# Row sums of |m| in a two-layer graph and expert kernel: from VectorE and GpSimd additions to four-column-group matmuls, with the zero rows written chunk by chunk

## What was changed

The sums are taken by PE. ScalarE writes |m| of a block into one of eight buffers. For each four blocks PE runs four matmuls with a stationary operand of ones, 128 rows by 32 columns; block i of the four writes PSUM partitions 32i to 32i+31 of bank d1, over all 40 blocks of the chunk. Operands are f32. At the chunk's end ScalarE copies the bank to SBUF and four small matmuls against 1/32 add the four groups of partitions. GpSimd and VectorE make no more additions. Bank u1 is not used by the shared expert in this loop any more: its four parts take turns in u0. The zero rows of a chunk are written while that chunk is aggregated (8 transfers, and the last tile's in chunk 0), still by ScalarE. Some buffers of the table that follows the loop share memory with others.

```diff
+ABS_BUFS = 8
+GROUPS = P // 32
...
-    mabs = sb("mabs", [P, 2, CW])
-    absum = sb("absum", [P, CW])
+    mabs = sb("mabs", [P, ABS_BUFS, CW])
...
+    absum = term
+    passed = aggf[:, 0:TILES * E].rearrange("p (t e) -> p t e", e=E)
+    shifted = aggf[:, CW - TILES * E:].rearrange("p (t e) -> p t e", e=E)
+    over_limit = aggf[:, TILES * E:TILES * E + E * CH].rearrange("p (e c) -> p e c", e=E)
...
-    ones = sb("ones", [P, 1])
-    ones_row = sb("ones_row", [1, P])
+    ones = sb("ones", [P, P])
+    groups = sb("groups", [P, 1])
+    ones_row = ones[0:1, :]
...
-    def adds_on_vector(k, b):
-
-        if isinstance(k, int) and k < DEFER:
-            return b % 2 == 0 if k else b % 4 == 0
-        return b % 2 == 1 and A_AT["scatter"] <= b + 2 < A_AT["scatter"] + 2 * TB
-
-    def add_abs(eng, k, b):
-
-        wait(eng, abs_made, k * NB + b + 1)
-        wait(eng, abs_added, k * (NB - 1) + b - 1)
-        eng.tensor_tensor(absum[:], mabs[:, b % 2, :], absum[:], ALU.add).then_inc(abs_added, 1)
...
-            wait(pe, ffn_gelu, j * HID[0] + hb - 1)
-            at, u = slice(hb * P, (hb + 1) * P), ubank[hb % 2]
+            wait(pe, ffn_gelu, j * HID[0] + hb)
+            at, u = slice(hb * P, (hb + 1) * P), ubank[0]
...
+                if agg and s >= 6 and s % GROUPS == 2:
+                    add_abs(k, s // GROUPS - 1)
+                if mid and s == 3:
                     j = k - 1
-                    wait(pe, abs_added, k * (NB - 1))
+                    wait(pe, abs_copied, k)
                     wait(pe, posn_read, j)
                     for t in range(TB):
-                        last = pe.matmul(misc[:, t:t + 1], absum[:, t * P:(t + 1) * P], ones[:],
+                        last = pe.matmul(misc[:, t:t + 1], absum[:, t * P:(t + 1) * P], groups[:],
                                          start=True, stop=True)
                     last.then_inc(rowsum_made, 1)
...
+        def add_abs(k, g):
+
+            wait(pe, abs_made, k * NB + (g + 1) * GROUPS)
+            if g == 0:
+                wait(pe, abs_copied, k)
+            for i in range(GROUPS):
+                last = pe.matmul(dbank[1][32 * i:32 * i + 32, :], ones[:, 0:32], mabs[:, (g * GROUPS + i) % ABS_BUFS, :],
+                                 start=g == 0, stop=g == NB // GROUPS - 1)
+            last.then_inc(abs_added, 1)
+
...
+            if t == 1 and hb == 0:
+                pe.wait_ge(abs_copied, CH)
...
-        def null_rows(i):
-
-            act.wait_ge(nulls_set, 1)
+        def null_rows(k, e):
+
+
             nulls = yo[:].rearrange("p y t d -> p (y t d)")[:, 0:TB * ROW]
-            if i < CH:
-                for e in range(E):
-                    at = e * REGION + i * TILE
-                    act.dma_start(rows_dram[at:at + TILE, :].rearrange("(p q) d -> p (q d)", p=P), nulls
-                                  ).then_inc(rows_nulled[min(i, 2)], 16)
+            done = rows_nulled[min(k, 2) if isinstance(k, int) else 2]
+            if e == 0:
+                act.wait_ge(nulls_set, 1)
+                if not isinstance(k, int):
+                    wait(act, done, 16 * E * (k - 2))
+                    carry(act, act_carried)
+            if isinstance(k, int):
+                at = LAST_ROW if e == E else e * REGION + k * TILE
+                to = rows_dram[at:at + TILE, :]
             else:
-                act.dma_start(rows_dram[LAST_ROW:, :].rearrange("(p q) d -> p (q d)", p=P), nulls
-                              ).then_inc(rows_nulled[min(i, 2)], 16)
+                to = rows_dram[bass.ds(k * TILE + e * REGION, TILE), :]
+            act.dma_start(to.rearrange("(p q) d -> p (q d)", p=P), nulls).then_inc(done, 16)
...
-                    if s >= 8 and s % 3 == 2 and (s - 8) // 3 <= CH:
-                        null_rows((s - 8) // 3)
...
+                if agg and s >= 6 and s % 4 == 2 and (s - 6) // 4 <= (E if isinstance(k, int) and k == 0 else E - 1):
+                    null_rows(k, (s - 6) // 4)
                 if mid and s == A_AT["aggregate"]:
                     wait(act, SA["agg_blocks"], k * NB)
                     wait(act, SA["agg_turned"], j)
                     act.copy(aggf[:], abank[:]).then_inc(SA["aggf_made"], 1)
+                if mid and s == 1:
+                    wait(act, abs_added, k * (NB // GROUPS))
+                    wait(act, rowsum_made, j)
+                    act.copy(absum[:], dbank[1][:]).then_inc(abs_copied, 1)
                 if run_ffn and s in A_AT["up"]:
                     i, hb = k - 2, A_AT["up"].index(s)
                     wait(act, ffn_up, i * HID[0] + hb + 1)
                     wait(act, ffn_down, i * HID[0] + (1 if hb >= H_BUFS else 0))
-                    act.activation(h[:, hb % H_BUFS, :], ubank[hb % 2][:], ACT.Gelu, bias=b1[:, hb:hb + 1]
+                    act.activation(h[:, hb % H_BUFS, :], ubank[0][:], ACT.Gelu, bias=b1[:, hb:hb + 1]
                                    ).then_inc(ffn_gelu, 1)
                 if agg and 1 <= s <= NB:
                     b = s - 1
                     wait(act, m_made, k * NB + b + 1)
-                    if b == 0:
-                        wait(act, rowsum_made, k)
-                    else:
-                        wait(act, abs_added, k * (NB - 1) + max(b - 2, 0))
-                    act.activation(mabs[:, b % 2, :] if b else absum[:], m[:, b % M_BUFS, :], ACT.Abs
-                                   ).then_inc(abs_made, 1)
+                    if b % GROUPS == 0:
+                        wait(act, abs_added, k * (NB // GROUPS) + b // GROUPS + 1 - ABS_BUFS // GROUPS)
+                    act.activation(mabs[:, b % ABS_BUFS, :], m[:, b % M_BUFS, :], ACT.Abs).then_inc(abs_made, 1)
...
-                if agg and 3 <= s < NB + 2 and adds_on_vector(k, s - 2):
-                    add_abs(dve, k, s - 2)
...
-                if mid and s == 2:
+                if mid and s == 4:
...
+        def scatter_rows(layer, g, i):
 
             t, c = divmod(i, 2)
             if i == 0:
                 wait(pool, row_doubled, g + 1)
                 wait(pool, idx_made, g + 1)
                 wait(pool, weights_made, g + 1)
-                if isinstance(g, int) and g < 2:
-                    pool.wait_ge(rows_nulled[g], 16 * E)
-                elif isinstance(g, int):
-                    pool.wait_ge(rows_nulled[2], 16 * (E * (CH - 2) + 1))
+                if layer == 0 and isinstance(g, int) and g < 2:
+                    pool.wait_ge(rows_nulled[g], 16 * (1 + E if g == 0 else E))
+                elif layer == 0:
+                    wait(pool, rows_nulled[2], 16 * E * (g - 1))
...
-                if agg and 3 <= s < NB + 2 and not adds_on_vector(k, s - 2):
-                    add_abs(pool, k, s - 2)
```

More of the change, by code:

```diff
@@ L193, in bass_two_layer_gnn_moe_kernel @@
     inner = sb("inner", [P, TB])
-    over_limit = sb("over_limit", [P, E, CH])
     ntile = sb("ntile", [P, E])
@@ L197, in bass_two_layer_gnn_moe_kernel @@
     shift = sb("shift", [P, 2, E])
-    passed = sb("passed", [P, TILES, E])
-    shifted = sb("shifted", [P, TILES, E])
     tile_e = sb("tile_e", [P, TILES])
@@ L203, in bass_two_layer_gnn_moe_kernel @@
     table = sb("table", [P, 2, 2, TILES], U32)
-    drop = sb("drop", [P, 2, TILES, TB])
+    drop = sb("drop", [P, TILES, TB])
     ids = sb("ids", [P, YO_BUFS, TB], U32)
@@ L238, in bass_two_layer_gnn_moe_kernel @@
     dve_carried, pool_carried, sp_carried = sem("dve_carried"), sem("pool_carried"), sem("sp_carried")
+    act_carried = sem("act_carried")
     setup_chain, setup_rstd = sem("setup_chain"), sem("setup_rstd")
@@ L244, in bass_two_layer_gnn_moe_kernel @@
     late_read, edges_read, redge_chain = sem("late_read"), sem("edges_read"), sem("redge_chain")
+    abs_copied = sem("abs_copied")
     graph_weights_landed, h0_landed = sem("graph_weights_landed"), sem("h0_landed")
@@ L556, in shared_down @@
                 for t in range(TB):
-                    pe.matmul(dbank[0][:, t * P:(t + 1) * P], ones_row[:], b2rows[0:1, 0, :], start=t == 0, stop=False,
+                    pe.matmul(dbank[0][:, t * P:(t + 1) * P], ones_row, b2rows[0:1, 0, :], start=t == 0, stop=False,
                               skip_group_check=True)
@@ L626, in a_iteration @@
                     turn_b2()
-                if mid and s == 1:
+                if agg and s >= 6 and s % GROUPS == 2:
+                    add_abs(k, s // GROUPS - 1)
+                if mid and s == 3:
                     j = k - 1
-                    wait(pe, abs_added, k * (NB - 1))
+                    wait(pe, abs_copied, k)
                     wait(pe, posn_read, j)
                     for t in range(TB):
-                        last = pe.matmul(misc[:, t:t + 1], absum[:, t * P:(t + 1) * P], ones[:],
+                        last = pe.matmul(misc[:, t:t + 1], absum[:, t * P:(t + 1) * P], groups[:],
                                          start=True, stop=True)
@@ L1108, in make_table @@
```

(30 more changed lines are left out.)

## What the kernel has to compute

```python
def _L0_gnn_ref(input, A, h0, y):              # N = 5000, F = 128, 16 classes
    adj = A * (y @ y.T)
    row_l1 = jnp.maximum(jnp.sum(jnp.abs(adj), axis=1, keepdims=True), EPS)
    adj = adj / row_l1
    support = adj @ input
    return (1.0 - AL) * support + AL * h0
...
x = x + _L0_gnn_ref(_layernorm(x), adj, L0_gnn_h0, L0_gnn_y)
x = x + _L0_ffn_ref(_layernorm(x), ...)        # shared expert (hidden 512) + top 2 of 8 experts
x = x + _L1_gnn_ref(_layernorm(x), adj, adj, ...)   # also sum_j adj[i,j] * adj[j,i]
x = x + _L1_ffn_ref(_layernorm(x), ...)        # top 2 of 8 experts (hidden 256)
```

## Baseline

| what | value |
|---|---|
| time, median of 3 runs | 1938.49 us (1930.33 to 1942.17) |
| profiled execution: time, span | 1940.99 us, 1939.2 us |
| PE, DVE, ACT, POOL busy over the span | 72%, 67%, 33%, 52% |
| additions into absum: POOL | 330, 458.9 us, mean 1391 ns |
| additions into absum: DVE | 60, median 688 ns |
| PE matmuls agg<-m,xn (two instructions for a block) | 800, 483.6 us |
| products of adjacency and transpose on DVE, L1260 | 320, 320.0 us, mean 1002 ns, median 687 ns |
| mean granted TensorE clock | 0.862 |
| first m to last product of the first loop | about 16 us to 1040 us |

### One profiled run, no edit

The page is one execution under the profiler, slowest core; times in us unless marked ns, Lnnn a source line. Parts: engine busy times, 40 slices in busy tenths (PEclk is TensorE's granted clock), DMA queues, the critical chain, the costliest instruction groups (busy, mean ns, idle before and its releaser), DMA issues. The chain is left out here.

```text
span 1939.2 us, 23686 instructions
## 1 busy us (share of the span) xinstructions
PE 1403.7 (72%) x5510; PEld 882.1 (45%) x5510; DVE 1306.6 (67%) x3129; ACT 638.0 (33%) x1048; POOL 1008.4 (52%) x820
## 2 busy tenths in 40 slices
PE   4565677767676766767676799976999999836762
PEld 1232333333243333333334587862666666636662
DVE  6536598989899898979896222228777777733324
ACT  2213333223232232323222244431555555412321
POOL 4423566656656565656554254552355555546663
PEclk9777788979888787878887799998999999958876
DMA  9985679776767676767765355527888988624544
GB/s 315 390 301 150 243 284 310 275 288 256 285 241 290 233 293 251 268 248 277 270 246 225 133 178 168 178 90 260 285 303 295 308 304 294 209 80 143 154 143 176
DMA packets 132323, 467.32 MB, mean 241 GB/s; under 512 B 21759, under 2 KB 34082, under 8 KB 96258
## 3 DMA queue, kind: packets, MB, share of 16 engines
q1 hardware_dynamic: 90064, 405.42, 59.0%
q10 hardware_dynamic: 29330, 37.07, 5.8%
q0 software_dynamic: 12832, 23.81, 3.5%
HBM read 411.93 MB, written 59.51 MB: 243 GB/s over the span
## 5 line engine op out<-in xcount | busy, mean ns | idle before, releaser
L323 POOL TENSOR_TENSOR absum<-mabs,absum 128x512 f32<-128x512 f32 x330 | 458.9, 1391 | 380.6 <-ACT mabs L877 321.0
L621 PE MATMUL agg<-m,xn 128*128 128x512 f32 x800 | 483.6, 691 | 36.8 <-DVE m L1237 36.8
L605 PE MATMUL s<-ymov,ysta 128*128 (+1 forms) x400 | 270.9, 681 | 304.2 <-DVE m L1237 284.4
L877 ACT ACTIVATE mabs<-m 128x512 f32<-128x512 f32 x390 | 243.7, 630 | 627.6 <-DVE m L1237 399.6
L1237 DVE TENSOR_TENSOR m<-s,ring 128x512 f32<-128x512 f32 x400 | 272.5, 684 | 83.6 <-issue 39.8
L605 PEld LDWEIGHTS s<-ymov,ysta 128*128 128x128 f32 x400 | 88.3, 221 | 528.0 <-DVE m L1237 468.5
L1260 DVE CUSTOM_DVE_ANT_0 junk<-ring 128x512 bf16<-128x512 f32 x320 | 320.0, 1002 | 12.3 <-DMA ring<-in_adj_out 12.1
L1472 POOL DMA_INDIRECT y_scratch<-yo,ids x216 | 213.0, 986 | 209.1 <-DVE yo L1151 131.0
L1463 POOL DMA_INDIRECT rows_scratch<-xrow,idx x160 | 199.8, 1249 | 122.3 <-issue 65.8
L621 PEld LDWEIGHTS agg<-m,xn 128*128 128x128 f32 x800 | 176.0, 222 | 109.2 <-DVE m L1237 50.8
L678 PE MATMUL d<-wb,h 128*128 128x128 f32 x1296 | 178.0, 291 | 41.2 <-ACT h L905 41.2
(11 more groups left out here) (189 smaller groups left out, 1940.6 us busy)
## 6 DMA issues: line engine op xcount, KB each, us to landing
ring<-in_adj_in SPq DMA_DIRECT2D x200, 1024.0 KB, 5.1
ring<-in_adj_out SPq DMA_DIRECT2D x80, 1024.0 KB
wb<-blob_scratch SPq DMA_DIRECT2D x27, 834.0 KB
rows_scratch<-yo ACTq DMA_DIRECT2D x81, 260.0 KB, 7.8
ring<-in_adj_in SPq DMA_DIRECT2D x80, 256.0 KB
ring<-in_adj_out SPq DMA_DIRECT2D x80, 256.0 KB
xt<-rows_scratch SPq DMA_DIRECT2D x54, 260.0 KB
wb<-blob_scratch SPq DMA_DIRECT2D x27, 449.0 KB
```

Source lines behind the costliest of these rows:

```text
L323: eng.tensor_tensor(absum[:], mabs[:, b % 2, :], absum[:], ALU.add).then_inc(abs_added, 1)
L605: pe.matmul(sbank[s % 2][:], ysta[:, s * P:(s + 1) * P], ymov[:, k % 2, :], start=True, stop=True).then_inc(s_made, 1)
L621: pe.matmul(abank[:], xn[:, b, :], m[:, b % M_BUFS, :], start=b == 0, stop=b == NB - 1).then_inc(S["agg_blocks"], 1)
L877: act.activation(mabs[:, b % 2, :] if b else absum[:], m[:, b % M_BUFS, :], ACT.Abs).then_inc(abs_made, 1)
```

## On the chip

Change in run time: -7.9%.

The kernel went from 1935.09 us (median of 4 runs, 1930.33 to 1942.17) to 1781.45 us (4 runs, 1780.3 to 1788.56). The ratio is 0.921, 95% interval 0.917 to 0.925. The forecast was 1855 us with a range of 1760 to 1960.

A forecast was written before the change was run, and what follows sets the result against it. The prediction took VectorE to set the pace of later first-loop chunks, with PE the limit afterwards. From 1938 us it took 48 for eight later chunks and 35 for chunks 0 and 1: 1855 us, range 1760 to 1960.

The forecast's parts named there:

- VectorE's relief: Later first-loop chunks: without GpSimd's additions products give back 13 us, other operations some 7, own additions about 3; VectorE about 65.
- what the new matmuls cost PE: Later first-loop chunks: 40 more f32 matmuls add 14 to 34 us of PE; likeliest chunk about 95 us, 48 us saved.
- overlap by halves only: Later chunks: column groups follow in order, four blocks cost 3.4 us, 34 us a chunk; the chunk stays near 100 us.
- the price of one f32 matmul: PE in the first loop: two instructions of 680 ns make one f32 matmul, so 1.36 us at this clock.
- the side-by-side case: Later chunks: four column groups run wholly side by side, 14 us a chunk; PE stands at 85, chunk about 88 us.
- The floor of about 84 us from the transfers: Later chunks: DMA engines at 0.77 of 101 us, plus 2.1 MB of zero rows, come near 84 us.
- Chunks 0 and 1: First two chunks: 21 MB of zero rows fill 56 us of DMA and delay chunk 1; spreading them saves some 35 us.
- The way to the other side: First loop: column groups do not overlap, PE about 112 us a chunk, about 2005 us; slower by over 1% got 0.24.

## Looking back

### Why the prediction was right in direction and too small in size

**The main cause.** Of the 160 us between the two profiled executions, 102 come from chunks 2 to 9 (101.2 to 88.4 us each), where VectorE set the pace and GpSimd's additions stretched its operations. With the sums on PE and the zero rows left in chunk 0, the kernel took 1813.1 us, 0.933 of the kernel before; the zero rows moved alone gave 0.992.

How the additions cost time is shown for the larger part. With the zero rows written chunk by chunk and the additions left, chunks 3 to 9 took 102.6 us each; with the additions gone too they took 88.7, so 13.9 us is what the sums' move saves there. With 35 GpSimd additions a chunk put back in these chunks, read by nobody and waited for by nobody, a chunk took 96.7 us and VectorE's product of two SBUF operands 937 ns instead of 684. That accounts for 8.0 of the 13.9 us. Another 2.8 us is what VectorE's own four additions of a chunk took (0.69 us each), which the change also removed; no run tests them alone. About 3 us is left. The longer additions of the kernel before (1403 ns on average, against 1154 of the ones put back) and the waits for the |m| buffers are possible sources, both untested.

**VectorE's relief was forecast well.** The prediction put its work in a later chunk at 65 us instead of 87.5; it was 67 (on average over the later chunks 91 before and 67 after). It took the stretch of the products (1005 against 684 ns) for contention with GpSimd in SBUF, and the additions that nobody reads show just that. The Trainium skill, "SBUF — State Buffer", summary of rules for kernel authors, says that when VectorE has two SBUF inputs while GpSimd's operation reads SBUF, the second one to issue is blocked fully until the first is done; the trace agrees: a product that began with a 1.04 us addition took 1.57 us, and the multiplication with one operand in PSUM was untouched at 684 ns.

**The term that failed: what the new matmuls cost PE.** The prediction weighed 14 us a chunk (four column groups wholly side by side) against 34 us (overlap by halves only), took a value between the two as the likeliest, and got a chunk of 95 us and 48 us saved. Measured: 11 us of PE time, a chunk of 88.4 us, 102 us saved. Three errors lie in it.

First, four column groups do run side by side: eight instructions took 1.06 us in four column groups and 3.62 us when all went to one, and that kernel took 1905.5 us instead of 1781.5. The Trainium skill, "TensorE: Matmul & The Clock Gate", Part 3 on packing small matmuls, has 2.38 times for three column groups in its table; for four, with f32 operands, these traces show 3.4 times.

Second, the price of one f32 matmul, 1.36 us, was taken as twice the 680 ns mean of a row of the kernel before. The same row has 390 instructions in 231.6 us of busy time, 0.59 us each, as neighbouring matmuls overlap. By that one costs 1.19 us and the side-by-side case 12 us a chunk, near the 11 measured.

Third, PE's other work took less time after the change. Its mean granted clock over the later chunks rose from 0.85 to 0.95 (1.0 would be 2.4 GHz throughout), and the aggregation matmul fell from 684 to 619 ns; so with the new work in it PE's total was 73 us a chunk on average, against 71 before, and the old part of it had gone from 71 to about 62.

The side-by-side case of the prediction had a chunk of 88 us, which is what came, but for another reason: there PE stood at 85 us and was the limit. In fact PE was busy for 73 of 88.7 us, VectorE for 67, and the DMA share was 0.88. No engine alone sets such a chunk, and that the length fits is luck.

**The floor of about 84 us from the transfers** fits as a floor (no chunk was shorter than 83.7 us, and that one had a DMA share of 0.95), but it is not the only limit. Taking the 2.1 MB of zero rows out of each later chunk saved 2.2 us a chunk. VectorE's waits before m are now divided over loads (34.8 us in seven chunks), PE's s (31.7) and the start of a chunk (39.6, "issue"; 36.2 in the eight later chunks of the kernel before). What a further cut of one of them alone would bring stays open.

**Chunks 0 and 1: a fair sum, with half of its mechanism wrong.** The prediction said that 21 MB of zero rows filled the DMA engines in chunk 0 and delayed what chunk 1 waited for, and that both would gain, 35 us together. They gained 49.5, of which chunk 0 alone 41.7. That the engines were full in chunk 0 holds: their share was 1.04, and 0.75 with the zero rows spread out. But the harm went another way. In chunk 0 the trace of before shows ScalarE held for 4 to 9 us at a time by issuing eight transfers together, and |m|, hence everything, waiting for it (34.9 us in six waits). Spreading the zero rows alone, with the additions left as they were, ended chunk 0 28.9 us sooner; undoing it in the changed kernel cost 37.5 us.

The ten batches held ScalarE's queue for 60 us together, close to the 56 us that 21 MB take at 375 GB/s, so the full engines may be why a batch takes long to issue. Singly issued ones took 0.34 us even in a stretch of the kernel after with a DMA share of 1.03 (30 to 45 us). Whether batches would be as long with the engines less full was not tested.

Chunk 1 is held by something that the change left alone: ScalarE issues the copies of the expert weights, during which |m| waits 31.8 us before the change and 33.6 after. In the kernel before and in the one after:

```profile
126.96 12.35 ACTq L795 DMA_DIRECT2D blob_scratch<-in_w2p  x4
...
158.53 1.15 ACT L877 ACTIVATE mabs<-m 128x512 f32<-128x512 f32 x2 [31.84 <-issue]
```

```profile
82.80 12.31 ACTq L806 DMA_DIRECT2D blob_scratch<-in_w2p  x4
...
115.80 0.63 ACT L890 ACTIVATE mabs<-m 128x512 f32<-128x512 f32 x1 [33.64 <-issue]
```

Four of these transfers take 12.3 us of issue, and the whole series 33. Chunk 1 took 113.4 us with the zero rows moved alone and 104.7 with the sums moved alone, so its 7.8 us come from the sums. Reading that "issue" row ahead of time would have told the two chunks apart: it shows which engine stood still, which the DMA share does not.

**The way to the other side** was column groups that do not overlap, at 112 us a chunk and 2005 us. Built as a kernel, with all four matmuls in one column group, that took 96.2 us a chunk and 1905.5 us, 0.980 of the kernel before. The estimate added 48 us to PE's 71, which is 119 and not the 112 that it states, and it took 1.2 us for a matmul where the text had 1.36. In fact the new matmuls took 36 us of PE a chunk (3.62 us for each four), its other work about 57, and PE stood at 92 of 93 us.

**What stays open.** The part behind the first loop, whose program hardly differs, took 900 us before and 892 after in the profiled executions, and between 900 and 908 in the four other kernels. The 8 us are not shown to come from the change.

### What to carry to other kernels

Before moving work off an engine, look at what it does to its neighbours: GpSimd additions that kept the engine busy half of the time and that nobody waited for cost the loop 8 us in 97 by blocking VectorE's two-operand reads of SBUF. A sum over partitions or blocks can go to PE at a small price if PE has room and four 32-column matmuls are issued in a row to four column groups. PE's load should be summed from busy time divided by count and not from mean durations, and its old work may take less time once its gaps close. Transfers issued by an engine that also computes are better placed one by one between its operations than eight together.

### What the runs showed of the hardware that had not been expected

- An f32 matmul is two instructions, and the eight of four blocks overlap fully across column groups in program order: 1.06 us, where one f32 matmul of the same columns with 128 stationary columns takes 1.02.
- The granted clock of the later chunks was 0.85 with PE busy for 70% of them (before), 0.89 with 81% (GpSimd additions that nobody reads), 0.95 with 82% (after) and 0.98 with 97% (one column group).
- Eight 260 KB transfers issued together held ScalarE's queue for 3.9 to 12.3 us (the longest in the kernel with the zero rows put back); single ones took 0.34 us.
